# The first matmul of each product of the inverse takes 64 rows and 128 columns and carries the wait

## What was changed

The settle matmul goes. The first matmul of each product now takes the two left-hand blocks of pairs 0 and 1 on partitions 0 to 63, 128 columns in all, against the right-hand block of pair 0. It writes the bank's partitions 0 to 127; the upper 64 of these are written again by the next matmul, with the result that belongs there. The matmul that it stands in for (pair 0, lower half) is left out of the loop, so that 15 narrow ones follow. Each product waits for the one engine that copied the product before it, in place of both engines' counts. MFIN is changed likewise and keeps its two waits.

```diff
-        def settle_pe():
-            nc.tensor.matmul(PIB[0:32, 0:1], QRHS[:, 0, 0:32], QRHS[:, 0, 0:1], start=True, stop=True)
...
                         if what == "KT":
                             pe.wait_ge(kn_done, b + 1)
-
-                        pe.wait_ge(pinv_act, b * PINV_ACT[-1] + PINV_ACT[k])
-                        pe.wait_ge(pinv_dve, b * PINV_DVE[-1] + PINV_DVE[k])
-                        left, right = {...}[what]
-                        settle_pe()
+                        elif PINV[k - 1] in ("KT", "AT", "V"):
+                            pe.wait_ge(pinv_act, b * PINV_ACT[-1] + PINV_ACT[k])
+                        else:
+                            pe.wait_ge(pinv_dve, b * PINV_DVE[-1] + PINV_DVE[k])
+                        nc.tensor.matmul(PIB[:, 0:LM], left[0:64, 0:2, :].rearrange("p a m -> p (a m)"),
+                                         EYE[0:64, :] if right is None else right[0:64, 0, :], start=True, stop=True)
                         for p in range(PAIRS):
-                            for h in range(2):
+                            for h in range(0 if p else 1, 2):
                                 r = slice(64 * h, 64 * h + 64)
                                 mm = nc.tensor.matmul(PIB[r, p * LM:(p + 1) * LM], left[r, p, :],
...
                     elif kind == "MFIN":
                         pe.wait_ge(pinv_act, b * PINV_ACT[-1] + PINV_ACT[-1])
                         pe.wait_ge(y_done, b * PAIRS + PAIRS)
-                        settle_pe()
+                        nc.tensor.matmul(PIB[:, 0:DH], VTI[0:64, 0:2, :].rearrange("p a m -> p (a m)"), Y[0:64, 0, :],
+                                         start=True, stop=True)
                         for p in range(PAIRS):
-                            for h in range(2):
+                            for h in range(0 if p else 1, 2):
```

More of the change, by code:

```diff
@@ L597, in batch @@
                         _, k, what = st
+                        left, right = {"KT": (KN, None), "AT": (KN, VTI), "AN": (VTI, KN), "C": (ATI, T1),
+                                       "E": (ATI, T2), "V": (T1, VTI)}[what]
                         if what == "KT":
                             pe.wait_ge(kn_done, b + 1)
-                        pe.wait_ge(pinv_act, b * PINV_ACT[-1] + PINV_ACT[k])
-                        pe.wait_ge(pinv_dve, b * PINV_DVE[-1] + PINV_DVE[k])
-                        left, right = {"KT": (KN, None), "AT": (KN, VTI), "AN": (VTI, KN), "C": (ATI, T1),
-                                       "E": (ATI, T2), "V": (T1, VTI)}[what]
-                        settle_pe()
+                        elif PINV[k - 1] in ("KT", "AT", "V"):
[4 more added lines that the diff above has]
+                                         EYE[0:64, :] if right is None else right[0:64, 0, :], start=True, stop=True)
                         for p in range(PAIRS):
-                            for h in range(2):
+                            for h in range(0 if p else 1, 2):
                                 r = slice(64 * h, 64 * h + 64)
```

## The program it belongs to

```python
def _moore_penrose_pinv(x, num_iters):
    m = x.shape[-1]
    I = jnp.eye(m, dtype=x.dtype)
    V = x
    for _ in range(num_iters):                       # 6
        KV = x @ V
        V = 0.25 * V @ (13.0 * I - KV @ (15.0 * I - KV @ (7.0 * I - KV)))
    return V
...
q_l = q.reshape(b, h, m, l, dh).mean(axis=3)         # m = 64 landmarks
k_l = k.reshape(b, h, m, l, dh).mean(axis=3)
attn1 = softmax(einsum('bhid,bhjd->bhij', q, k_l))
attn2 = softmax(einsum('bhid,bhjd->bhij', q_l, k_l)) # 64 x 64 for each head
attn3 = softmax(einsum('bhid,bhjd->bhij', q_l, k))
attn2_inv = _moore_penrose_pinv(attn2, 6)
out = attn1 @ (attn2_inv @ (attn3 @ v))
```

## The kernel as it stood

| | before |
|---|---|
| time, median of 3 runs | 3413.13 us (3412.32 to 3416.56) |
| profiled execution: its own time | 3406.67 us |
| profiled execution: span | 3404.9 us |
| TensorE matmul busy (PE) | 3129.3 us, 92% |
| TensorE weight load busy (PEld) | 2680.4 us, 79% |
| VectorE (DVE) | 2299.7 us, 68% |
| ScalarE (ACT) | 1566.0 us, 46% |
| GpSimd (POOL) | 870.7 us, 26% |
| mean granted TensorE clock | 0.979 |
| settle matmuls (L272) | 256, 45.4 us busy |

### Profiler output for the unedited kernel

How to read it: one execution, slowest core, us unless ns; L and a number is a source line. 1 busy time by engine, 2 the same in 40 slices (tenths; PEclk the granted TensorE clock), 3 DMA queues, 4 the chain that set the end, 5 groups by cost and what they waited for, 6 DMA issues and landing times.

```text
span 3404.9 us, 71221 instructions
## 1 busy us (share of the span) xinstructions
PE 3129.3 (92%) x25600; PEld 2680.4 (79%) x25600; DVE 2299.7 (68%) x4397; ACT 1566.0 (46%) x2861; POOL 870.7 (26%) x1451
## 2 busy tenths in 40 slices
PE   3999989999899998999889998899989999899997
PEld 3888868887688886888778887788877888678885
DVE  5548865488654886458864588645886468764696
ACT  2444544445444544445544445444544445444454
POOL 1003520045200451005510055101550015500154
PEclk9999989999899999999999999999999999999998
DMA  5000120001200112001120011200111011210111
GB/s 188 1 26 26 49 100 1 26 31 44 100 1 26 38 37 100 1 26 38 50 88 2 32 32 52 86 1 33 44 56 69 2 38 38 87 38 2 38 40 47
DMA packets 64038, 147.70 MB, mean 43 GB/s; under 512 B 8336, under 2 KB 8336, under 8 KB 59152
## 3 DMA queue, kind: packets, MB, share of 16 engines
q1 hardware_dynamic: 47632, 114.58, 9.9%
q10 hardware_dynamic: 16128, 29.37, 2.3%
HBM read 106.17 MB, written 37.75 MB: 42 GB/s over the span
## 4 chain that ended last, share of the span: by engine, by line
PE 69%; DVE 9%; issue 9%; ACT 6%; POOL 5%; DMA 1%; ACTq 1%; POOLq 0%; SPq 0%; DVEq 0%
PE WORK L455 8%; PE WORK L457 8%; PE WORK L456 8%; PE EB L609 7%; PE SBANK L455 5%; PE SBANK L457 5%; PE SBANK L456 5%; PE WORK L577 4%; PE EB L588 4%; PE EB L648 3%; PE EB L455 3%; PE EB L456 2%; PE EB L457 2%; ACT ATH L894 2%; PE WORK L537 2%
## 5 line engine op out<-in xcount | busy, mean ns | idle before, releaser
L269 POOL TENSOR_TENSOR TINY<-HALF 128x1 f32<-128x1 f32 x8 | 1.6, 194 | 1567.6 <-PE SBANK L457 1567.6
L402 POOL TENSOR_TENSOR PR<-PR,SM 128x1024 f32<-128x1024 f32 x128 | 243.7, 1907 | 273.1 <-DVE SM L1125 264.0
L418 POOL TENSOR_TENSOR ZB<-ZB,X 128x512 f32<-128x512 f32 x128 | 165.3, 1291 | 557.8 <-DVE ZB L1139 557.8
L455 PE MATMUL SBANK<-XH,WQH 128*128 (+1 forms) x1024 | 298.9, 292 | 0.0
L457 PE MATMUL SBANK<-XH,WQL 128*128 (+1 forms) x1024 | 289.6, 283 | 0.0
L456 PE MATMUL SBANK<-XL,WQH 128*128 (+1 forms) x1024 | 289.5, 283 | 0.0
L1091 DVE TENSOR_TENSOR ETB<-WORK,ETB 128x512 fp32r<-128x512 f32 x256 | 174.3, 689 | 170.4 <-ACT ETB L830 169.7
L830 ACT CAST ETB<-WORK 128x512 fp32r<-128x512 f32 x256 | 148.9, 589 | 215.1 <-PE WORK L577 112.6
L866 ACT ACTIVATE ZB<-ZB,NMR,RSTD 128x512 f32<-128x512 f32 x128 | 104.3, 815 | 291.3 <-POOL NMR L413 291.3
L455 PE MATMUL EB<-WSH,OH 128*128 128x512 f32 x512 | 205.4, 401 | 22.9 <-DVE OL L1129 22.0
L1029 DVE SCALAR_TENSOR_TENSOR KTL<-WORK,BIAS,KTH 128x512 fp32r<-128x512 f32 x128 | 95.2, 749 | 182.8 <-ACT KTH L777 182.8
(11 more groups left out here) (178 smaller groups left out, 9360.0 us busy)
## 6 DMA issues: line engine op xcount, KB each, us to landing
E<-_attn_hidden_states_dram SPq DMA_DIRECT2D x128, 256.0 KB, 3.5
XR<-_attn_hidden_states_dram SPq DMA_DIRECT2D x128, 256.0 KB, 2.6
out_dram<-ZB ACTq DMA_DIRECT2D x112, 256.0 KB, 2.2
WSH<-wv_split SPq DMA_DIRECT2D x8, 1024.0 KB, 6.7
WSL<-wv_split SPq DMA_DIRECT2D x8, 1024.0 KB, 8.6
WSH<-wo_split SPq DMA_DIRECT2D x8, 1024.0 KB, 4.8
WSL<-wo_split SPq DMA_DIRECT2D x8, 1024.0 KB, 8.3
out_dram<-ZB SPq DMA_DIRECT2D x16, 256.0 KB, 2.4
```

What stands on the lines that cost most here:

```text
L402: nc.gpsimd.tensor_tensor(pr, pr, SM[:, s, :].rearrange("p (h a) -> p h a", a=1).to_broadcast([P, HEADS, LM]), ALU.mult).then_inc(b_norm, 1)
L418: nc.gpsimd.tensor_tensor(ZB[:, s, :], ZB[:, s, :], X1[:, s, :], ALU.add).then_inc(z_sum, 1)
L455: nc.tensor.matmul(out_ap, lh, rh, start=start, stop=False)
```

## Timing with the edit

New time over old: 1.015, so slower.

The changed kernel takes 3461.67 us in the median (3460.55 to 3464.25, 4 runs), the kernel before in the same comparison 3413.39 us (3412.32 to 3416.56, 4 runs). The ratio is 1.015, 95% interval 1.0137 to 1.0163: slower by 48.3 us. The prediction said 3403 us and faster.

A forecast was written before the change was run, and what follows sets the result against it. The prediction took TensorE to bound the kernel: matmul costs level, about 0.02 us from the entry gap and 0.02 us from the wait, so 0.04 us times 256 = 10 us, giving 3403 us, 8 in 10 between 3383 and 3422 us.

The forecast's parts named there:

- 0.17 us back: At each product's head: the added 128-column float32 pair costs 0.17 us, the pace of the transposing pair among wide matmuls.
- The narrow pair: In each product's narrow run: dropping the first narrow pair saves 1.15 / 16 = 0.07 us.
- The entry gap: Between transposing pair and settle matmul: 0.09 us extra shrinks to 0.07 us, the price of a tile shape switch.
- its more hopeful case: At each product's entry: the gap belongs to the settle matmul alone, gaining 0.11 us a product, 28 us, time 3385 us.
- The dropped wait: In front of each product: waiting for one engine instead of two gives perhaps 0.02 us.
- a difference of 0.01 us in its favour: Per product: 0.11 + 0.07 us away against 0.17 us back, counted as level.
- The way to the other side: From wide pair to narrow tiles: another drain, 0.07 us a product, 18 us, 3431 us; slower by over 0.2%: 0.22.
- TensorE sets the pace: Where the change acts: TensorE is busy 92% of the span, so a slot given up counts nearly in full, 256 times.

## Review

### Why the prediction was wrong

**The main cause.** The first matmul of a product, 128 columns wide in float32, holds TensorE for 0.36 us before the narrow matmuls can start; the settle matmul that it replaced held it for 0.11 us, and the narrow pair that was dropped was worth 0.01 us. That is 0.24 us for each of 256 products, 61 us by this sum. The trace shows 7.3 or 7.4 us more in the stretch of each batch that holds the products, some 58 us in eight; the medians are 48.3 us apart, and the kernel before by itself took between 3405 and 3413 us in the median from one comparison to another. With nothing changed but the settle matmul, made into such a wide float32 pair on constants, the kernel before slowed by a ratio of 1.0197 to 3471.92 us, and its stretch became 179.3 us long, against 171.8 us before and 179.2 us with the change.

**What the 0.36 us are made of.** In the same tile of 64 rows and 128 columns, a bfloat16 matmul with one moving column took 0.10 us to the first narrow matmul (ratio 0.999). A float32r matmul, one instruction with two moving columns, took 0.20 us (ratio 1.0095): its weight load lasts 183 ns in place of 93 ns. Float32 with one moving column, which is two instructions and two weight loads, took 0.30 us (ratio 1.0168). With 64 moving columns it was 0.36 us. So some 0.10 us is the least of these forms, 0.10 us more comes with four-byte operands, most likely their slower load, 0.10 us with the second instruction and 0.06 us with the columns. The Trainium skill, "TensorE: Matmul & The Clock Gate", section "Weight-path perf modes — Fast Weight Load (FWL) and DoubleRow", says that the fast weight load is for operands other than float32. The 93 and 183 ns at the same tile agree with it in that two-byte weights load faster than four-byte ones; no run here shows the mode itself.

**The step that failed: "0.17 us back".** The prediction priced the wide pair by the float32 pair that transposes a block, 0.17 us from its start to that of the next matmul when it stands among full-size matmuls. The weight loads show why this doesn't carry over. First the transposing pair at that place in the trace before (its first matmul starts at 591.42 us, the next one's at 591.59 us), then the wide pair in the trace after (its first matmul starts at 554.82 us, the first narrow one at 555.18 us):

```profile
591.31 0.31 PEld L595 LDWEIGHTS WORK<-EYE,YS 128*128 128x128 f32 x2
591.48 0.48 PEld L537 LDWEIGHTS WORK<-IDENT,VST 128*128 128x128 f32 x4
...
554.81 0.29 PEld L603 LDWEIGHTS EB<-VTI,T 64*128 64x128 f32 x2
555.18 1.00 PEld L608 LDWEIGHTS EB<-VTI,T 64*64 64x64 f32 x30
```

Among full-size matmuls the pair's loads begin 0.11 us before its first matmul, under the work in front, and the next matmul's load begins 0.11 us ahead, under the pair. At the head of a product the tile shape changes on both sides, and neither load begins ahead: that of the wide pair begins with the pair, and that of the narrow tiles only when the pair's 0.36 us are over. The prediction had seen 0.24 us for such a pair behind a change of shape, with a full-size matmul following, but booked the difference against the gap in front of the settle matmul. With the change on both sides the term measured 0.36 us: mis-sized by 0.19 us, or 49 us over 256 products. This alone turns the forecast gain of 10 us into a loss.

**The narrow pair was priced at the mean.** 1.15 / 16 = 0.07 us was counted as saved for the dropped pair. The run of narrow matmuls went from 1.08 to 1.07 us only: 0.06 us a product too much, 15 us. In the trace before the 32 narrow instructions start in 16 couples, one couple every 0.06 us; in the trace after the 30 make 14 couples and two single ones, each with a slot of 0.06 us to itself. Leaving out one matmul took away one side of two couples and no slot.

**The entry gap was taken to shrink.** The time from the transposing pair to the settle matmul is 0.09 us longer than that from the same pair to an ordinary transpose. The prediction let this gap go from 0.09 to 0.07 us, and in its more hopeful case vanish with the settle matmul. It stayed: 0.26 us from the transposing pair to the settle matmul before, 0.27 us to the wide pair after. It belongs to the change of tile shape and not to the settle matmul as such. With a settle matmul of 128 rows and 128 columns, the shape of the work in front, it fell to 0.17 us, and the kernel became faster, by a ratio of 0.9961 (some 14 us). The Trainium skill, "TensorEngine Tiling (Array Packing)", section "Key Properties", states that changing the tiling mode drains the engine. The trace agrees at the entry, with 0.09 us. But the shape changed twice before and twice after, so the number of changes doesn't explain the loss.

**The dropped wait was given perhaps 0.02 us.** It is worth nothing that shows: with one wait in place of two in front of 31 of a batch's 32 products and everything else as before, the ratio was 1.0011 (0.9999 to 1.0023), and the time from the transposing pair to the settle matmul 0.27 us. The four misses make up 0.19 + 0.06 + 0.02 + 0.02 = 0.29 us; the prediction had also called level a difference of 0.01 us in its favour. The remaining 0.28 us lie between the 0.04 us that it promised for a product and the 0.24 us that a product lost.

**The way to the other side was named with the wrong mechanism.** For the case of a slowdown the prediction put 0.07 us on a second drain between the wide and the narrow tiles, and 3431 us. With the settle matmul put into the wide shape in bfloat16, the step to the narrow tiles took 0.10 us, as with the old one, and the ratio was 0.999: the change of shape there costs nothing extra, and the loads and the columns of the float32 pair do.

**What was right.** TensorE sets the pace there, and what it gains or loses at a product counts nearly in full: 0.24 us for each of the 31 products that lie between the two ends of the stretch would be 7.4 us, and the stretch grew by 7.3 or 7.4 us.

### What to carry to other kernels

A tiny matmul that only carries a wait isn't dear: what counts is how long it holds the array before the next tile shape can load, and 0.10 us in bfloat16 with one column was the least here. Folding it into a useful float32 matmul turned a slot with one short load into two long loads and a stream at a place where nothing overlaps them. If such a matmul is needed between full-size and narrow tiles, try the shape of the work in front of it, which gained some 14 us here; before counting on a dropped small matmul, look whether it shares its slot with a neighbour; and price a matmul at a change of tile shape by a row that stands at such a change on both sides, not by its pace among its like.

### What the runs showed of the hardware

- Behind full-size work, a one-column bfloat16 matmul over 128 by 128 began 0.17 us after the transposing pair, over 128 by 32 or 64 by 128 only after 0.26 to 0.27 us; but the step from it to 64 by 64 float32 tiles was 0.10 to 0.11 us from all three shapes.
- The bfloat16 weight load took nearly the same for three shapes: in the median 93 ns for 128 by 32 and for 64 by 128, 96 ns for 128 by 128 (up to 153 ns, as at the product shown, where it ran ahead under another matmul). Four-byte weights over 64 by 128 took 183 ns.
- With a bfloat16 settle matmul in the full 128 by 128 shape, its weight load began 0.11 us ahead of it at 80 of 256 products. In front of the first narrow matmul, where the shape changes, the load began within 0.01 us of the matmul at all 256, before as after.
- The 64 by 64 float32 instructions started in couples, a couple every 0.06 us. Dropping one of sixteen matmuls shortened the run from 1.08 to 1.07 us, where its mean pace would say 0.07 us.
- The first narrow matmul carrying the wait itself, with no matmul in front of it, wasn't tried.
